# Eight-core decay attention and sparse FFN: the order of the lead-in on the load queue, on ScalarE and before the first product

## The chip, the cores and the metric

The kernel runs on all 8 cores of one Trainium2 chip, each core with its own 2048 of the 16384 rows and no exchange between cores. The time is the device time of the slowest core in microseconds. Three runs of the kernel before gave 2805.25, 2805.84 and 2806.17 us, median 2805.84. All rows below are of core 3, the slowest in the profiled execution.

## The reference, cut to what matters

Each row x of 2048 values goes through two residual layers. `ln` is layer norm over the row, `scan(z, d)` the running sum s[j] = d*s[j-1] + z[j]. The triangular matrices Wr and Wc with decays clipped to 0.9 to 1 are, applied to a row, one scan each:

```python
u  = ln(x)
a  = scan(u * w0, d0) + w1 * scan(u, d1) + bias
y  = x + ln(a)
v  = ln(y)
hh = silu(v @ w_gate) * (v @ w_up)            # 8192 wide
hh = keep_2_largest_magnitudes_of_every_4(hh)
out = y + ln(hh @ w_down)
```

## The kernel before

**Tiles.** A core's 2048 rows are 16 tiles of 128 rows (i = 0 to 15), four tiles make a group (g = 0 to 3). The attention part works on tiles with rows on partitions. Its result v is transposed and copied to vT, where a group of 512 rows is the moving operand of the products with w_gate and w_up.

**Steps of a tile.** Each has a name in the planner. ScalarE: F1 (L707, row sum of x, then the negative mean nmx), F3 (L736, u = x minus mean), F2 (L709, sum of squares, L727 and L730 logarithm and exponential to rx), R2 (L740 to L747, the same statistics of the attention result in S1), V1 (L750 to L759, the same of y), V2 (L765, normalised y as bf16 into vst), CV (L779, two copies of 1024 columns from PSUM to vT, one after each half of the transposes). VectorE, in this fixed order: C0 (L589, u times w0b), SC0 and SC1 (L595, L601, the scans), MW (L608, times w1b), TT (L612, sum), MB (L618, times rx plus bias); and YY (L625, y = x + normalised a), which needs R2. TensorE: TR (L502, 16 transposes of vst). Of vst, S1, S0 and u there is one buffer each, so F3(i) waits for SC1(i-1), and V2(i) for TR(i-1). The digit or bracket behind a step names its tile: CV(2) is CV of tile 2.

**Products.** A slot q is one chunk of 128 columns of both weight matrices for one group: 2 x 16 matmuls (L522 and L525 in turn, k = 0 to 15) into PSUM, then Silu on ScalarE (L792), a product on VectorE (L640), and after four slots the 2-of-4 mask. The first 20 slots belong to group 0 alone; the next 40 alternate between groups 0 and 1. From slot 256 on the second stage runs (L545, down). The first product of a group waits for all its copies, `s_vcp` at 8 (g+1).

**What sets the order.** Engines work strictly in the order of their lists. `plan()` runs through a made-up time with the costs in `US` and assigns each attention step to a slot: ScalarE's steps of slot q stand before Silu(q), VectorE's before its product of q, transposes before TensorE's chunk q. In this planner ScalarE takes, when free, a Silu that is due, otherwise the first step of `ACTS` that is ready for at least 0.5 (1.0 behind the first slot); a transpose is placed at the first slot that is 5.0 (`LATE`) after it is ready. What falls before the first product all has slot 0. ScalarE's resulting order between V2(0) and the first Silu is F3(2), CV(0), R2(1), V1(1), F1(4), V2(1), F3(3), F2(4), CV(1), R2(2), V1(2), F1(5), V2(2), F3(4), F2(5), CV(2), R2(3), V1(3), F1(6), V2(3), F2(6), CV(3), F3(5), R2(4).

**Loads of the lead-in.** SP issues cpk (constants), x of tile 0, dvb (the two decay values), x of tile 1, eye, x of tiles 2 and 3. POOL issues w0b, waits for x of tile 0, issues w1b and bb (bias), waits for x of tiles 1 to 3, and then starts the weight loads (L447), of which those from the third on follow SC1 and MB of the tiles. cpk and dvb count on one semaphore, `d_c`; ScalarE's first instruction (L784, which brings in a table of functions first) and VectorE's first (L577) wait for both. w1b and bb count on `d_cg`, and MW of tile 0 waits for both:

```python
elif step == MW:
    if i == 0:
        v.wait_ge(d_cg, 32)
```

Of the kernel before, what the change touches and what calls it, by code (L numbers as in the profile page):

```python
# [19 lines left out]
NT = R // 128  # L20
# [39 lines left out]
C0, SC0, SC1, MW, MB, TT, YY, F1, F2, F3, R2, V1, V2, CV, TR = range(15)  # L60
CHAIN = [C0, SC0, SC1, MW, TT, MB]
ACTS = [CV, R2, V1, V2, F3, F2, F1]

US = {C0: 2.4, SC0: 4.5, SC1: 4.5, MW: 2.4, MB: 2.4, TT: 2.5, YY: 2.7, F1: 2.6, F2: 3.3,
      F3: 2.2, R2: 3.4, V1: 3.7, V2: 2.3, CV: 2.0, TR: 1.7}
CHUNK, SILU, HMUL, MASK, LOAD = 6.93, 0.95, 0.75, 7.0, 12.0
LATE = 5.0


def plan():  # L70

    vec, sca, ten = ([[] for _ in range(NSLOT)] for _ in range(3))
    end, x_in, chunk, silu, hmul = {}, {i: 10.0 + 4.0 * i for i in range(4)}, {}, {}, {}
    nxt = [0] * 15

    def at(i, k):
        return 0.0 if i < 0 else end.get((i, k), 1e9)

    def ready(i, k):
        return {F1: max(x_in.get(i, 1e9), at(i - 1, F2)), F2: at(i, F1),
                F3: max(at(i, F1), at(i - 1, SC1)), R2: at(i, MB), V1: at(i, YY),
                V2: max(at(i, V1), at(i - 1, TR)), CV: at(i, TR),
                TR: max(at(i, V2), at(i - 1, CV)),
                C0: max(at(i, F3), at(i - 1, MB)),
                SC0: max(at(i, C0), at(i - 1, YY) if i == NG else 0.0),
                SC1: max(at(i, SC0), at(i - 1, YY)), MW: at(i, SC1), TT: at(i, MW),
                MB: max(at(i, TT), at(i, F2)), YY: at(i, R2)}[k]

    def give(table, q, i, k, t):
        end[i, k] = t + US[k]
        nxt[k] += 1
        table[q].append((i, k))
        return end[i, k]

    tp = ta = tv = 0.0
    qp = qa = qv = 0
    while nxt[CV] < NT:
        t = min(tp, ta, tv)  # L100
        if t == tp:
            g, sp = UNITS[qp // 4]
            free = qp < 3 or hmul.get(qp - 3, 1e9) <= t
            has_v = at(4 * g + 3, CV) <= t
            i = nxt[TR]
            if i < NT and ready(i, TR) + (LATE if qp else 0.5) <= t and (free or not has_v):
                tp = give(ten, qp, i, TR, t)
            elif free and has_v:
                tp = chunk[qp] = t + CHUNK
                qp += 1  # L110
            else:
                tp += 0.1
        elif t == ta:
            todo = [k for k in ACTS if nxt[k] < NT and ready(nxt[k], k) + (1.0 if qp else 0.5) <= t]
            if chunk.get(qa, 1e9) <= t and (qa < 2 or hmul.get(qa - 2, 1e9) <= t):
                ta = silu[qa] = t + SILU
                qa += 1
            elif todo:
                i, k = nxt[todo[0]], todo[0]
                ta = give(sca, qa, i, k, t)  # L120
                if k == V2 and i in X_NEXT:
                    x_in[X_NEXT[i]] = max(ta, at(i, YY) + LOAD) + LOAD
            else:
                ta += 0.1
        else:
            n = sum(nxt[k] for k in CHAIN)
            if silu.get(qv, 1e9) <= t:
                tv = hmul[qv] = t + HMUL
                qv += 1
                tv += MASK if qv % 4 == 0 else 0.0  # L130
            elif nxt[YY] < NT and ready(nxt[YY], YY) + 0.2 <= t:
                tv = give(vec, qv, nxt[YY], YY, t)
            elif n < 6 * NT and ready(n // 6, CHAIN[n % 6]) + 0.1 <= t:
                tv = give(vec, qv, n // 6, CHAIN[n % 6], t)
            else:
                tv += 0.1
    return vec, sca, ten
# [30 lines left out]
def build_core():  # L168
# [16 lines left out]
    with st:  # L185
# [77 lines left out]
        def sem(name):  # L263
            return st.enter_context(nc.semaphore(name))

        d_c = sem("d_c")
        d_eye = sem("d_eye")
        d_c0 = sem("d_c0")
        d_cg = sem("d_cg")
# [20 lines left out]
        s_vcp = sem("s_vcp")  # L290
# [26 lines left out]
        def _(y):  # L317
# [10 lines left out]
                y.dma_start(out=y_d[i * 128:i * 128 + 128, :],  # L328
                            in_=xt[x_buf(i)][:, :]).then_inc(d_y[x_buf(i)], 16)

            y.dma_start(out=cpk[:, :], in_=cpk_d[:, :]).then_inc(d_c, 16)
            load_x(0)
            y.dma_start(out=dvb[:, :], in_=dv_d[:, :]).then_inc(d_c, 16)
            load_x(1)
            y.dma_start(out=eye[:, :], in_=eye_d[:, :]).then_inc(d_eye, 16)
            load_x(2)
# [154 lines left out]
        @block.tensor  # L491
        def _(t):
            t.wait_ge(d_eye, 16)

            def transposes(i):
                t.wait_ge(s_vst, i + 1)
                for b in range(2):
                    if i:
                        t.wait_ge(s_vcp, 2 * (i - 1) + b + 1)
                    for k in range(8):  # L500
                        kk = 8 * b + k
                        tr = t.transpose(tp[b][:, k * 128:(k + 1) * 128],  # L502
                                         vst[:, kk * 128:(kk + 1) * 128], eye[:, :])
                    tr.then_inc(s_tr, 1)

            for u in range(NU):
                g, sp = UNITS[u]
                for r in range(4):
                    q = 4 * u + r
                    for i, _ in TEN[q]:  # L510
                        transposes(i)
                    n = load_of(u, r)
                    wp = wpk[BUF[n]]
                    t.wait_ge(d_wg[BUF[n]], landed(n))
                    if r == 0:
                        t.wait_ge(s_vcp, 8 * (g + 1))
                    if q >= 3:
                        t.wait_ge(s_silu, q - 2)
                        t.wait_ge(s_h, q - 2)
                    for k in range(KT):  # L520
                        mv = vT[:, (g * KT + k) * G:(g * KT + k) * G + G]
                        t.matmul(gp[q % 3], wp[:, 256 * k:256 * k + 128], mv,  # L522
                                 start=(k == 0), stop=(k == KT - 1),
                                 skip_group_check=True)
                        mm = t.matmul(pp[q % 3], wp[:, 256 * k + 128:256 * k + 256], mv,  # L525
                                      start=(k == 0), stop=(k == KT - 1),
                                      skip_group_check=True)
                    mm.then_inc(s_gu, 1)

            bank = [ps[0], ps[1]] + [x for i in range(3) for x in  # L530
                                     (gp[(NSLOT + i) % 3], pp[(NSLOT + i) % 3])]
            def down(b, sc, rt, q):

                z = bank[2 * rt + q]
                n = b * NSC + sc
                if sc == 0:
                    if b:
                        t.wait_ge(s_zc, 8 * (b - 1) + 2 * rt + q + 1)
                    elif rt == 0:
                        t.wait_ge(s_vcp, 2 * NT)  # L540
                    elif q == 0:
                        t.wait_ge(s_silu, NSLOT - 3 + rt)
                        t.wait_ge(s_h, NSLOT - 3 + rt)
                for c in range(8):
                    mm = t.matmul(  # L545
                        z, hsb[sc][:, c * G + rt * 128:c * G + rt * 128 + 128],
                        wdb[n % NWB][:, c * HD + q * 512:c * HD + q * 512 + 512],
                        start=(sc == 0 and c == 0), stop=(sc == NSC - 1 and c == 7),
                        skip_group_check=True)
                if sc == NSC - 1:  # L550
                    mm.then_inc(s_z, 1)
                elif rt == 3 and q == 1:
                    mm.then_inc(s_b, 1)

            for b in range(NB):
                last = b == NB - 1
                for sc in range(NSC):
                    n = b * NSC + sc
                    t.wait_ge(d_wb[n % NWB], 16 * (n // NWB + 1))
                    if b % 2 == 0:  # L560
                        t.wait_ge(d_hb[sc], 16 * (b // 2 + 1))
                    if last and sc >= NSC - 2:
                        continue
                    for rt in range(4):
                        for q in range(2):
                            down(b, sc, rt, q)
                if last:

                    for rt in range(4):
                        for q in range(2):  # L570
                            down(b, NSC - 2, rt, q)
                            down(b, NSC - 1, rt, q)

        @block.vector
        def _(v):
            v.wait_ge(d_c, 32)
            v.tensor_scalar_max(dvc[:, :], dvb[:, :], cpk[:, C09:C09 + 1]).then_inc(s_dvc, 1)  # L577
            v.wait_ge(s_dvc, 1)
            v.tensor_scalar_min(dvc[:, :], dvc[:, :], cpk[:, ONE:ONE + 1]).then_inc(s_dvc, 1)
# [118 lines left out]
        def _(s):  # L698
# [81 lines left out]
                           ).then_inc(s_vcp, 1)  # L780


            s.wait_ge(d_c, 32)
            s.activation(lx[:, 0:1], cpk[:, ONE:ONE + 1], AF.Ln).then_inc(s_jk, 1)  # L784
            nj += 1
            for q in range(NSLOT):
# [94 lines left out]
```

## Time and profile before

| what | value |
|---|---|
| median of three runs | 2805.84 us |
| profiled execution, device time | 2807.49 us |
| its span, core 3 (all cores: 2802.6 to 2805.9) | 2805.9 us |
| TensorE busy | 2673.1 us, 95% |
| VectorE busy | 945.6 us, 34% |
| ScalarE busy | 567.9 us, 20% |
| chain that ended last: TensorE, ScalarE, VectorE, issue, DMA | 87%, 4%, 3%, 3%, 2% |
| granted clock of TensorE, every core | 0.998 |

The span runs from the first instruction of the core to its last. "Idle before, <-releaser" behind a row says how long the engine stood still before that instruction and what let it go. In rows of stretches the columns are the stretch, its length, the busy time with the number of instructions of TensorE's matmuls, TensorE's weight loads, VectorE, ScalarE and POOL, then the granted clock, the DMA share and GB/s.

### The profile page before, as it was taken

What the parts mean: (1) busy time and instruction counts of PE and PEld (TensorE: products, weight loads), DVE (VectorE), ACT (ScalarE), POOL (GpSimd) and SP (SyncE); (2) the same over time, 40 slices, a digit from 0 to 9 for tenths busy, and PEclk for the clock granted to TensorE, in tenths of its full rate; (3) what the DMA queues carried; (4) which work ended last, traced back from release to release, by engine and by line L of the source; (5) the groups of instructions that cost most, each with busy time, mean ns of one, the idle gap of its engine ahead of it and who ended that gap; (6) DMA issues with size and microseconds to landing.
All of it is one profiled execution on the core that took longest, in us unless ns stands there. A gap on an engine that the chain in (4) does not pass through costs nothing.

```text
span 2805.9 us, 30950 instructions; the slowest of 8 cores (2802.6 to 2805.9 us)
## 1 busy us (share of the span) xinstructions
PE 2673.1 (95%) x12544; PEld 1220.0 (43%) x12544; DVE 945.6 (34%) x1058; ACT 567.9 (20%) x798; POOL 162.0 (6%) x310
## 2 busy tenths in 40 slices
PE   0399999999999999999999999999999999999997
PEld 0144444444444444444444444444444444444443
DVE  7988998323232323323232323231002002002002
ACT  5787776100000000000000000000002001001002
POOL 1001000100000001100000000000000000000000
PEclk9999999999999999999999999999999999999999
DMA  8799766655776598992743725537568567667642
GB/s 180 153 191 197 166 150 132 119 92 79 112 113 98 82 141 129 133 135 42 113 63 65 113 45 83 75 113 260 204 232 280 192 217 266 216 209 247 233 150 90
DMA packets 76668, 414.67 MB, mean 148 GB/s; under 512 B 8432, under 2 KB 8432, under 8 KB 60272
## 3 DMA queue, kind: packets, MB, share of 16 engines
q0 software_dynamic: 44064, 176.70, 39.9%
q1 hardware_dynamic: 32464, 235.98, 25.0%
q8 instruction: 102, 1.67, 0.3%
q14 instruction: 38, 0.31, 0.1%
HBM read 489.72 MB, written 100.66 MB: 210 GB/s over the span
## 4 chain that ended last, share of the span: by engine, by line
PE 87%; ACT 4%; DVE 3%; issue 3%; DMA 2%; ACTq 0%; DVEq 0%; SPq 0%
PE ps L545 31%; PE ps L522 28%; PE ps L525 28%; ACT junk L709 1%; DMA xt<-x 1%; DVE S L601 1%; ACT junk L707 1%; DVE S L612 1%; DVE S L608 1%; DMA yd<-xt 0%; DMA dvb<-dv 0%; ACT sg L792 0%; DVE S L589 0%; ACT L727 0%; DVE S L595 0%
## 5 line engine op out<-in xcount | busy, mean ns | idle before, releaser
L522 PE MATMUL ps<-vT,wpk 128*128 128x512 bf16 x4096 | 1553.8, 379 | 2.5 <-ACT vT L779 2.5
L525 PE MATMUL ps<-vT,wpk 128*128 128x512 bf16 x4096 | 1553.7, 379 | 0.0
L545 PE MATMUL ps<-wdb,hsb 128*128 128x512 bf16 x4096 | 884.2, 379 | 0.0
L522 PEld LDWEIGHTS ps<-vT,wpk 128*128 128x128 bf16 x4096 | 401.1, 98 | 485.4 <-issue 4.4
L545 PEld LDWEIGHTS ps<-wdb,hsb 128*128 128x128 bf16 x4096 | 400.8, 98 | 483.3
L525 PEld LDWEIGHTS ps<-vT,wpk 128*128 128x128 bf16 x4096 | 401.1, 98 | 482.5 <-issue 1.4
L640 DVE TENSOR_TENSOR h<-sg,ps 128x512 bf16<-128x512 f32 x256 | 175.7, 686 | 983.2 <-ACT sg L792 981.0
L792 ACT ACTIVATE sg<-ps 128x512 f32<-128x512 f32 x256 | 152.7, 597 | 1304.4 <-PE ps L525 1304.0
L838 DVE BATCH_NORM_STATS2 st6z<-zb 128x6 f32<-128x512 f32 x64 | 43.1, 689 | 680.6 <-ACT zb L820 680.6
L447 POOL DMA_DIRECT2D wpk<-gu x208 | 110.7, 537 | 1631.2 <-PE ps L525 1551.7
L820 ACT COPY zb<-ps 128x512 f32<-128x512 f32 x64 | 37.0, 583 | 704.2 <-PE ps L545 704.2
L502 PE MATMUL ps<-eye_s,vst 128*128 128x128 bf16 x256 | 20.1, 242 | 114.3 <-ACT vst L765 114.3
L661 DVE TENSOR_TENSOR habs<-habs,t 128x2048 bf16<-128x2048 bf16 x64 | 78.4, 1225 | 6.7
L664 DVE TENSOR_TENSOR h<-h,habs 128x2048 bf16<-128x2048 bf16 x64 | 78.4, 1225 | 6.7
L595 DVE TENSOR_TENSOR_SCAN S<-dvc,S 128x2048 f32<-128x2048 f32 x16 | 70.8, 4425 | 1.5
L601 DVE TENSOR_TENSOR_SCAN S<-dvc,u 128x2048 f32<-128x2048 f32 x16 | 70.7, 4417 | 0.2
L693 DVE SCALAR_TENSOR_TENSOR zb<-zb,rz,yb 128x1024 f32<-128x1024 f32 x32 | 39.6, 1280 | 89.6 <-DMA yb<-yd 89.6
L502 PEld LDWEIGHTS ps<-eye_s,vst 128*128 128x128 bf16 x256 | 18.1, 110 | 118.3 <-issue 115.9
L810 ACT ACTIVATE zb<-zb,nbz 128x1024 f32<-128x1024 f32 x32 | 35.7, 1140 | 94.1 <-DVE zb L693 93.8
L483 POOL DMA_DIRECT2D out<-zb x15 | 8.0, 536 | 746.4 <-ACT zb L810 746.4
L644 DVE TENSOR_SCALAR habs<-h 128x2048 uint16<-128x2048 uint16 x64 | 44.5, 695 | 6.7
L650 DVE TENSOR_TENSOR mx<-habs 128x1024 bf16<-128x1024 bf16 x64 | 44.3, 693 | 6.7
(55 smaller groups left out, 726.5 us busy)
## 6 DMA issues: line engine op xcount, KB each, us to landing
wdb<-wdc SPq DMA_DIRECT2D x64, 2048.0 KB, 10.4
wpk<-gu POOLq DMA_DIRECT2D x208, 512.0 KB, 14.2
hsd<-h SPq DMA_DIRECT2D x64, 512.0 KB, 9.6
wdc<-wd POOLq DMA_DIRECT2D x64, 512.0 KB, 23.4
hsb<-hsd SPq DMA_DIRECT2D x32, 1024.0 KB, 12.6
xt<-x SPq DMA_DIRECT2D x16, 1024.0 KB, 12.4
yd<-xt SPq DMA_DIRECT2D x16, 1024.0 KB, 10.5
yb<-yd POOLq DMA_DIRECT2D x16, 1024.0 KB, 19.7
```

The costliest lines, as they stand in the source:

```text
L447: p.dma_start(out=wpk[BUF[n]][:, q * HB:(q + 1) * HB], in_=gu_d[c, :, q * HB:(q + 1) * HB]).then_inc(d_wg[BUF[n]], 16)
L522: t.matmul(gp[q % 3], wp[:, 256 * k:256 * k + 128], mv, start=(k == 0), stop=(k == KT - 1), skip_group_check=True)
L525: mm = t.matmul(pp[q % 3], wp[:, 256 * k + 128:256 * k + 256], mv, start=(k == 0), stop=(k == KT - 1), skip_group_check=True)
L545: mm = t.matmul(z, hsb[sc][:, c * G + rt * 128:c * G + rt * 128 + 128], wdb[n % NWB][:, c * HD + q * 512:c * HD + q * 512 + 512], start=(s ...
L595: v.tensor_tensor_scan(S0[:, :], dvc[:, 0:1].broadcast_to([128, D]), S0[:, :], 0.0, ALU.mult, ALU.add).then_inc(s_att, 1)
L601: v.tensor_tensor_scan(S1[:, :], dvc[:, 1:2].broadcast_to([128, D]), u_[:, :], 0.0, ALU.mult, ALU.add).then_inc(s_att, 1)
L640: v.tensor_tensor(hb[:, r * G:(r + 1) * G], sg[q % 2][:, :], pp[q % 3], ALU.mult).then_inc(s_h, 1)
L644: v.tensor_scalar(habs.bitcast(U16)[:, :], hb.bitcast(U16)[:, :], 0x7FFF, None, ALU.bitwise_and).then_inc(s_msk, 1)
L650: v.tensor_tensor(mxv, hv[:, :, 0, :], hv[:, :, 1, :], ALU.max)
L661: v.tensor_tensor(h3, h3, t1[:, :].unsqueeze(1).broadcast_to([128, 4, G]), ALU.is_ge).then_inc(s_msk, 1)
L664: v.tensor_tensor(hb[:, :], hb[:, :], habs[:, :], ALU.mult).then_inc(s_hs, 1)
L792: s.activation(sg[q % 2][:, :], gp[q % 3], AF.Silu).then_inc(s_silu, 1)
```

## The change

Five edits. SP issues dvb ahead of x of tile 0, and cpk and dvb get a semaphore each; ScalarE's first instruction waits for cpk alone. The planner's arrival times of x are changed, and C0 is planned no earlier than w0b's. As long as not all four copies of group 0 are placed, ScalarE's list is chosen from `FIRST` instead of `ACTS` with a delay of 0.3 instead of 0.5; while R2 of a tile of group 0 is open, a step is held back that would overlap an R2, V1 or V2 becoming ready, and no F1 or F2 is taken once YY(2) and F3(4) are placed; from R2(3) on only the critical steps and F3(4) are taken. TensorE's first product of each group waits for the first half of the last tile's copy (`8 g + 7`), and before k = 8 for the second.

```diff
@@ -60,11 +60,13 @@
 C0, SC0, SC1, MW, MB, TT, YY, F1, F2, F3, R2, V1, V2, CV, TR = range(15)
 CHAIN = [C0, SC0, SC1, MW, TT, MB]
 ACTS = [CV, R2, V1, V2, F3, F2, F1]
+FIRST = [R2, V1, V2, F3, CV, F2, F1]
 
 US = {C0: 2.4, SC0: 4.5, SC1: 4.5, MW: 2.4, MB: 2.4, TT: 2.5, YY: 2.7, F1: 2.6, F2: 3.3,
       F3: 2.2, R2: 3.4, V1: 3.7, V2: 2.3, CV: 2.0, TR: 1.7}
 CHUNK, SILU, HMUL, MASK, LOAD = 6.93, 0.95, 0.75, 7.0, 12.0
 LATE = 5.0
+W0B_IN = 13.3
 
 
 def plan():
@@ -72,7 +74,7 @@
 
 
     vec, sca, ten = ([[] for _ in range(NSLOT)] for _ in range(3))
-    end, x_in, chunk, silu, hmul = {}, {i: 10.0 + 4.0 * i for i in range(4)}, {}, {}, {}
+    end, x_in, chunk, silu, hmul = {}, {0: 9.1, 1: 15.0, 2: 22.0, 3: 29.5}, {}, {}, {}
     nxt = [0] * 15
 
     def at(i, k):
@@ -83,7 +85,7 @@
                 F3: max(at(i, F1), at(i - 1, SC1)), R2: at(i, MB), V1: at(i, YY),
                 V2: max(at(i, V1), at(i - 1, TR)), CV: at(i, TR),
                 TR: max(at(i, V2), at(i - 1, CV)),
-                C0: max(at(i, F3), at(i - 1, MB)),
+                C0: max(at(i, F3), at(i - 1, MB), W0B_IN),
                 SC0: max(at(i, C0), at(i - 1, YY) if i == NG else 0.0),
                 SC1: max(at(i, SC0), at(i - 1, YY)), MW: at(i, SC1), TT: at(i, MW),
                 MB: max(at(i, TT), at(i, F2)), YY: at(i, R2)}[k]
@@ -111,7 +113,17 @@
             else:
                 tp += 0.1
         elif t == ta:
-            todo = [k for k in ACTS if nxt[k] < NT and ready(nxt[k], k) + (1.0 if qp else 0.5) <= t]
+            todo = [k for k in (ACTS if nxt[CV] >= 4 else FIRST)
+                    if nxt[k] < NT and ready(nxt[k], k) + (1.0 if qp else 0.3) <= t]
+            if nxt[CV] < 4 and nxt[R2] < 4:
+
+                soon = [ready(nxt[k], k) for k in (R2, V1, V2)]
+                todo = [k for k in todo if k in (R2, V1, V2)
+                        or not any(t < r < t + US[k] - 0.6 for r in soon)]
+                if nxt[YY] >= 3 and nxt[F3] > 4:
+                    todo = [k for k in todo if k not in (F1, F2)]
+            elif nxt[CV] < 4:
+                todo = [k for k in todo if k in (R2, V1, V2, CV) or k == F3 and nxt[F3] < 5]
             if chunk.get(qa, 1e9) <= t and (qa < 2 or hmul.get(qa - 2, 1e9) <= t):
                 ta = silu[qa] = t + SILU
                 qa += 1
@@ -263,7 +275,8 @@
         def sem(name):
             return st.enter_context(nc.semaphore(name))
 
-        d_c = sem("d_c")
+        d_cp = sem("d_cp")
+        d_dv = sem("d_dv")
         d_eye = sem("d_eye")
         d_c0 = sem("d_c0")
         d_cg = sem("d_cg")
@@ -328,9 +341,9 @@
                 y.dma_start(out=y_d[i * 128:i * 128 + 128, :],
                             in_=xt[x_buf(i)][:, :]).then_inc(d_y[x_buf(i)], 16)
 
-            y.dma_start(out=cpk[:, :], in_=cpk_d[:, :]).then_inc(d_c, 16)
+            y.dma_start(out=cpk[:, :], in_=cpk_d[:, :]).then_inc(d_cp, 16)
+            y.dma_start(out=dvb[:, :], in_=dv_d[:, :]).then_inc(d_dv, 16)
             load_x(0)
-            y.dma_start(out=dvb[:, :], in_=dv_d[:, :]).then_inc(d_c, 16)
             load_x(1)
             y.dma_start(out=eye[:, :], in_=eye_d[:, :]).then_inc(d_eye, 16)
             load_x(2)
@@ -513,11 +526,13 @@
                     wp = wpk[BUF[n]]
                     t.wait_ge(d_wg[BUF[n]], landed(n))
                     if r == 0:
-                        t.wait_ge(s_vcp, 8 * (g + 1))
+                        t.wait_ge(s_vcp, 8 * g + 7)
                     if q >= 3:
                         t.wait_ge(s_silu, q - 2)
                         t.wait_ge(s_h, q - 2)
                     for k in range(KT):
+                        if r == 0 and k == 8:
+                            t.wait_ge(s_vcp, 8 * (g + 1))
                         mv = vT[:, (g * KT + k) * G:(g * KT + k) * G + G]
                         t.matmul(gp[q % 3], wp[:, 256 * k:256 * k + 128], mv,
                                  start=(k == 0), stop=(k == KT - 1),
@@ -573,7 +588,8 @@
 
         @block.vector
         def _(v):
-            v.wait_ge(d_c, 32)
+            v.wait_ge(d_cp, 16)
+            v.wait_ge(d_dv, 16)
             v.tensor_scalar_max(dvc[:, :], dvb[:, :], cpk[:, C09:C09 + 1]).then_inc(s_dvc, 1)
             v.wait_ge(s_dvc, 1)
             v.tensor_scalar_min(dvc[:, :], dvc[:, :], cpk[:, ONE:ONE + 1]).then_inc(s_dvc, 1)
@@ -780,7 +796,7 @@
                            ).then_inc(s_vcp, 1)
 
 
-            s.wait_ge(d_c, 32)
+            s.wait_ge(d_cp, 16)
             s.activation(lx[:, 0:1], cpk[:, ONE:ONE + 1], AF.Ln).then_inc(s_jk, 1)
             nj += 1
             for q in range(NSLOT):
```

## Rows read from the trace of the kernel before

**Rows 1.** Waits of TensorE over the whole run (total us, times, longest):

```profile
PE ps L502 <- ACT vst L765: 114.3, 6, 53.1
```

**Rows 2.** Timeline of the first 31 us (start us, us, engine line, out<-in):

```profile
1.50 0.42 SPq L323 DMA_DIRECT2D xt<-x  x1
1.59 0.67 POOL L426 DMA_DIRECT2D w0b_s<-w0b  x1 [0.89 <-POOLq L169]
1.97 0.42 SPq L333 DMA_DIRECT2D dvb<-dv  x1
...
9.05 0.54 POOL L428 DMA_DIRECT2D w1b_s<-w1b  x1 [6.79 <-DMA xt<-x]
9.57 0.54 POOL L429 DMA_DIRECT2D bb_s<-bb  x1
13.48 1.28 ACT L784 ACT_TABLE_LOAD   x1 [13.48 <-DMA dvb<-dv]
...
15.07 1.91 ACT L707 ACTIVATE junk<-xt 128x2048 bf16<-128x2048 f32 x1
...
19.56 2.29 DVE L589 TENSOR_TENSOR S<-u,w0b_s 128x2048 f32<-128x2048 bf16 x1 [5.48 <-ACT u L736]
...
30.80 2.29 DVE L608 TENSOR_TENSOR S<-S,w1b_s 128x2048 f32<-128x2048 f32 x1
```

**Rows 3.** DMA issues of the first 120 us (size each, median us to landing):

```profile
w0b_s<-w0b POOLq DMA_DIRECT2D x1, 512.0 KB, 11.6
...
bb_s<-bb POOLq DMA_DIRECT2D x1, 512.0 KB, 18.1
...
cpk_s<-cpk SPq DMA_DIRECT2D x1, 4.0 KB, 2.0
dvb<-dv SPq DMA_DIRECT2D x1, 1.0 KB, 11.4
```

**Rows 4.** L323, issue between 1.2 and 1.8 us (tile 0's x):

```profile
DMA to landing us min/median/max: 7.0/7.0/7.0
```

**Rows 5.** Busy time by engine in stretches (stretch, length, busy, instructions):

```profile
30.80:101.11 70.31, 5.60 (x48) 4.89 (x48) 68.17 (x34) 50.94 (x67) 8.28 (x16) 1.00 1.00 189
...
122.58:127.20 4.62, 4.62 (x12) 1.62 (x13) 4.34 (x4) 3.38 (x3) 0.00 (x0) 1.00 0.02 4
127.20:131.80 4.60, 4.60 (x23) 2.12 (x22) 4.50 (x2) 1.17 (x4) 0.00 (x0) 1.00 0.00 0
```

**Rows 6.** Timeline, end of group 0, 97 to 106 us:

```profile
97.05 1.99 ACT L736 ACTIVATE u<-xt,nmx 128x2048 bf16<-128x2048 f32 x1
...
101.03 0.08 DVE L618 DVE_READ_ACCUMULATOR S<-S,rx,bb_s 128x1 f32 x1
...
101.89 1.91 ACT L779 COPY vT<-ps 128x1024 bf16<-128x1024 bf16 x2
103.69 0.21 ACT L740 ACTIVATE nma<-sa 128x1 f32<-128x1 f32 x1
```

**Rows 7.** Timeline, end of group 0, 106 to 123 us:

```profile
106.93 2.35 DVE L625 SCALAR_TENSOR_TENSOR xt<-S,ra,xt 128x2048 f32<-128x2048 f32 x1 [3.42 <-ACT ra L747]
...
112.60 0.29 ACT L759 ACTIVATE by<-nmy,ry 128x1 f32<-128x1 f32 x1
...
113.63 1.91 ACT L707 ACTIVATE junk<-xt 128x2048 bf16<-128x2048 f32 x1 [0.74 <-DMA xt<-x]
...
115.87 2.09 ACT L765 ACTIVATE vst<-xt,by,ry 128x2048 bf16<-128x2048 f32 x1
...
118.21 1.87 PE L502 MATMUL ps<-eye_s,vst 128*128 128x128 bf16 x16 [18.95 <-ACT vst L765]
...
120.53 1.91 ACT L779 COPY vT<-ps 128x1024 bf16<-128x1024 bf16 x2
...
122.58 0.59 PE L522 MATMUL ps<-vT,wpk 128*128 128x512 bf16 x1 [2.51 <-ACT vT L779]
```

**Rows 8.** Waits of TensorE from 122.5 us to the end:

```profile
PE ps L502 <- ACT vst L765: 1.7, 2, 1.3
```

## The prediction

> **What bounds the kernel now.** I read the page first: TensorE is busy 95% of the span, and its row in the 40 slices is 9 from the third slice to the last but one. Next come the waits of TensorE over the whole run [rows 1]: 114.3 us behind the write of vst (L765); another 2.51 us stand before its first product, behind the copy to vT (L779) [rows 7]. From 122.5 us on only 1.7 us of the first kind is left [rows 8]. So nearly all that TensorE loses lies before its first product at 122.58 us [rows 7]. Behind that instant it is a solid block, and whatever moves the first product moves the end by as much, unless waits come back inside the block.
>
> What sets 122.58? The timeline of the first 31 us [rows 2] and the stretches [rows 5] give three parts:
>
> - Head, 0 to 30.80 us, where w1b's multiply (L608) of tile 0 begins. ScalarE's first act, a table load at 13.48, waits for dvb. That landed at 1.97 + 11.4 = 13.4 us [rows 2, 3], behind the megabyte of tile 0's x, which was there at 1.50 + 7.0 = 8.5 us [rows 2, 4]. The reader is to see that x sat there for 5 us while a 1 KB load was awaited.
> - Middle, 30.80 to 101.11: VectorE is busy 68.17 of 70.31 us in 34 instructions [rows 5], so 0.06 us between two. It is the bound and nothing in the diff shortens it.
> - Tail, 101.11 (tile 3's MB ends, [rows 6]) to 122.58: one tile passed between ScalarE, VectorE and TensorE, 21.47 us long, of which ScalarE spends part on other tiles.
>
> **Head.** ScalarE now waits for cpk alone, landed at about 3 us by its 2.0 us [rows 3] from an issue near 1.1 us (dvb's, the next but one on the same queue, stands at 1.97). Its table load of 1.28 us is over by 4.5 us, before x is there. x is issued one SP slot later: 0.47 us, the distance between 1.50 and 1.97 [rows 2]. POOL saw x at 9.05, so tile 0's F1 begins near 9.1 to 9.5; I take 9.4. From F1 to C0 it was 19.56 - 15.07 = 4.49 us, so C0 begins at 13.9; w0b is in at 1.59 + 11.6 = 13.2 us [rows 2, 3] and dvb long before. From C0 to MW it was 30.80 - 19.56 = 11.24 us, so VectorE could begin MW at 25.1. It can't: MW of tile 0 also waits for d_cg, that is w1b and bb, and the diff leaves both behind tile 0's x on POOL. bb was issued at 9.57 and took 18.1 us [rows 2, 3]: 27.7 us. In the kernel before this wait was covered by 3.1 us; now it ends last. With x seen up to 0.47 us later bb comes at 28.1. The head gives 30.80 - 28.1 = 2.7 us, not the 5.7 that C0 gains. Bounds: 5.9 (bb in by 24.9) and 1.1 (x, then bb, late by the whole 2.0 us of a small load). I stay close to bb's own row.
>
> By the Trainium skill (DMA: Bandwidth & Descriptors, "Queues, rings and completion order") each DMA engine takes a queue's descriptors in ring order and a semaphore's increment lands after all earlier writes of that engine. The trace agrees for dvb's 11.4 us beside cpk's 2.0. The same rule makes x the one that queues now; with it in full the head is worth the lower bound just given.
>
> **Middle.** It keeps its 70.31 us if no F3 or F2 is late for VectorE. I followed the new planner rules. Up to F3(3) ScalarE's order is unchanged. Then CV(1) goes ahead of F2(4), which falls behind R2(2); after V2(2) it is F3(4), CV(2), R2(3), V1(3), V2(3), CV(3), with F2(5), F1(6) and F2(6) all behind CV(3). VectorE's order is the same as far as CV(3). Nothing among the moved steps is needed before C0(5) or MB(5), so the middle costs 0. MB(3) ends at 98.4.
>
> **Tail.** Step by step, as time after MB(3)'s end:
>
> - R2(3). Before, CV(2) ran at 101.89 behind F2(5), and R2's first instruction came at 103.69, 2.58 us after MB(3) [rows 6]. F3(4) runs 97.05 to 99.04 [rows 6], so without F2(5) the 1.9 us of CV(2) end near 101.0, just as MB(3) does. R2 starts after 0.1: 2.5 us gained. R2 to YY keeps 106.93 - 103.69 = 3.24.
> - V1(3), V2(3). by is done at 112.89, V2 starts at 115.87 because F1(6) (113.63, after 0.74 us of waiting for its x) stands between [rows 7]. Without it V2 starts 0.1 after by: 2.9 gained.
> - CV(3). Transposes to copy: 2.32 us before, since F2(6) held ScalarE [rows 7]. The 16 transposes take 1.87, half of them 0.94; with 0.15 for the release the first copy starts 1.1 after the first transpose: 1.2 gained. Bounds: 1.4, and 0.45 if it needs all sixteen.
> - First product. It waited for two copies of together 1.91 us plus 0.14 [rows 7], now for one: 0.95 gained. The second half is awaited before k = 8, that is after 16 matmuls. At the rate of the first stretch (12 in 4.62 us against 23 in the next 4.60, [rows 5]) these take 6.2 us, the second copy 0.96, so it is covered even at the fast rate (3.2 us). I give the slow start neither gain nor loss; the whole of it costs about 4.62 / 2 = 2.3 us, which bounds both.
>
> Sum of the tail: 2.5 + 2.9 + 1.2 + 0.95 = 7.5. With the head: 10.2 us, first product at 112.4.
>
> **Behind the first product.** Here something is given back. TensorE starts 10.2 us earlier, while VectorE's YY(3), from which all later tiles follow, is earlier by 2.7 + 2.5 = 5.2. So the attention steps of tiles 4 to 15 have 5.0 us less lead. The planner places each transpose in a fixed slot of TensorE's list; by my working its own lead from YY(3)'s start to the end of CV(3) falls from 17.2 to 13.8 us, so it allows for 3.4 of the 5.0. The other 1.6 are not planned for, and the trace shows waits here already: two, of 1.7 together [rows 8]. A wait paid once restores the lead of the tiles behind it, so I take 1.5, bounds 0 and 5.0.
>
> One rule of the Trainium skill speaks against the new order (ScalarE: Activation LUTs, "Table sets: the hidden batching unit"): functions of different table sets cost a load at each switch, and F2(6) and R2(4), with a logarithm each, now run after the first Silu. The load takes 1.28 us here [rows 2], so two there-and-back pairs add 5.1 us of ScalarE; by the page's figure of about 2.66 us with its drain it would be an estimated 10.6. It is ScalarE's time, off the path unless a vst is late.
>
> **The time.** 10.2 - 1.5 = 8.7 us. The profiled execution took 2807.49 us, 1.6 around a span of 2805.9, so 2798.8; the median of the runs lies 1.65 lower: **2797.1 us**, 0.31% faster. A difference under 0.2% (5.6 us) can't be told from none.
>
> **Rivals.**
>
> - Head in full: bb, with fewer bytes in flight beside x, is in by 25 us and VectorE sets the head. 3 us more: 2794. For it: POOL issues nothing else then. Against: x of tiles 1 to 3, w1b and bb are the same bytes as before. Chance 0.1.
> - Given back later: the lead of the later tiles is short by the whole 5.0 us, at the transposes that waited before, as ScalarE's added table loads are in no planned cost. 10.2 - 5.0 = 5.2: 2800.6. For it: rows 8, at zero margin. Against: both waits of rows 8 are short, and the first one paid moves TensorE back for the rest. Chance 0.15.
> - The reordering misses its target: F1(5) still precedes V2(2), and its x lands only just in time; if late, V2(2), CV(2) and with them R2(3) slip, and the 2.5 us of R2 are lost. 2799.6. Chance 0.08.
> - Slower. Place: the 12 later transposes, in TensorE's own queue with all products behind them. If each waits as long as the longest seen, 1.3 us [rows 8], that is 15.6 us against 10.2: 2811. It decides from 10.2 / 12 = 0.85 us a tile. It needs ScalarE to fall behind anew at each tile; against it, ScalarE is busy only 50.94 of 70.31 us even in the middle stretch. Chance 0.04.
> - The forecast, 0.63, by itself 2794.5 to 2800.
>
> Range for 8 in 10: 2792.5 (rival one with the start of TensorE a little quicker) to 2803 (the give-back in full, with head at its lower bound). Faster by over 0.2% needs 2800.2 or less: most of the forecast (0.6), rival one (0.1), half of the third and a little of the second, 0.81. Slower 0.04. Within 0.2%: 0.15.
>
> **What would show it.** Right: the first table load near 3 us; C0(0) near 14, and a new idle stretch of VectorE before L608 of some 3 us, released by the DMA of bb; between MB(3) and YY(3) 3.3 us; no F1 or F2 of tile 6 before CV(3); first product near 112.4 with one L779 of 1 us before it and the other beside it. Wrong: an idle VectorE between 30 and 98 us; CV(2) after MB(3)'s end; waits at L502 of more than 5 us after the first product; a wait at k = 8.

## The result

| | kernel before | changed kernel |
|---|---|---|
| median of 8 runs each | 2806.16 us | 2797.12 us |
| again, in a later job on one chip (10 and 5 runs) | 2805.74 us | 2796.27 us |
| profiled execution, device time | 2807.49 us | 2800.71 us |
| spans of the eight cores in it | 2802.6 to 2805.9 | 2793.4 to 2799.1 |

The ratio is 0.9968, 95% interval 0.9956 to 0.9981 (later job: 0.9966, 0.9953 to 0.9979). The kernel is 9.0 us or 0.32% faster.

The page of the changed kernel, line of TensorE to POOL in section 1 and the chain by engine:

```profile
PE 2677.6 (96%) x12544; PEld 1221.1 (44%) x12544; DVE 945.3 (34%) x1058; ACT 564.8 (20%) x796; POOL 162.1 (6%) x310
...
PE 95%; DVE 2%; issue 1%; DMA 1%; ACT 0%; SPq 0%; DVEq 0%; POOL 0%; ACTq 0%; POOLq 0%
```

ScalarE has gone from 4% of the chain to nearly nothing. In some executions one die was granted a lower clock than the other, as in the profiled one of the changed kernel (cores 0 and 1 had 0.81 between 118 and 148 us, cores 2 and 3 between 2760 and 2780 us, die 1 had 1.00 in both), so rows of after below are of core 7, and spans are compared over dies whose four cores all had 0.997 or more. The stretches of core 0 (first) and core 7 (second) show the first of these places (stretch, length, TensorE, weight loads, VectorE, ScalarE, POOL, clock, DMA share, GB/s):

```profile
110.00:200.00 90.00, 88.80 (x410) 40.51 (x411) 79.76 (x57) 66.62 (x86) 8.44 (x16) 0.94 0.72 138
...
110.00:200.00 90.00, 88.35 (x435) 41.59 (x436) 83.32 (x59) 70.54 (x90) 8.43 (x16) 1.00 0.82 158
```

So core 0 made 410 of TensorE's instructions there and core 7 made 435, and the spans of die 0 are 4 to 5 us longer than the 2793.4 to 2794.7 of die 1. In the later job all eight cores ended between 2793.5 and 2794.9.

**Head.** Timeline of core 7 to 31 us (start us, us, engine line), answering to [rows 2]:

```profile
1.50 0.42 SPq L345 DMA_DIRECT2D dvb<-dv  x1
1.58 0.67 POOL L439 DMA_DIRECT2D w0b_s<-w0b  x1 [0.88 <-POOLq L181]
1.97 0.89 SPq L336 DMA_DIRECT2D xt<-x  x2
2.73 1.28 ACT L800 ACT_TABLE_LOAD   x1 [2.73 <-DMA cpk_s<-cpk]
...
4.03 0.20 ACT L800 ACTIVATE lx<-cpk_s 128x1 f32<-128x1 f32 x1
...
12.65 1.91 ACT L723 ACTIVATE junk<-xt 128x2048 bf16<-128x2048 f32 x1 [8.42 <-DMA xt<-x]
13.08 0.53 POOL L441 DMA_DIRECT2D w1b_s<-w1b  x1 [10.84 <-DMA xt<-x]
13.61 0.54 POOL L442 DMA_DIRECT2D bb_s<-bb  x1
...
17.14 2.29 DVE L605 TENSOR_TENSOR S<-u,w0b_s 128x2048 f32<-128x2048 bf16 x1 [12.05 <-ACT u L752]
...
28.46 2.29 DVE L624 TENSOR_TENSOR S<-S,w1b_s 128x2048 f32<-128x2048 f32 x1 [0.18 <-DMA bb_s<-bb]
```

And the landing times (us from issue) in the same core, three by the DMA view, the last that of tile 0's x, beside [rows 3, 4]:

```profile
w0b_s<-w0b POOLq DMA_DIRECT2D x1, 512.0 KB, 10.6
...
bb_s<-bb POOLq DMA_DIRECT2D x1, 512.0 KB, 14.7
...
dvb<-dv SPq DMA_DIRECT2D x1, 1.0 KB, 2.9
...
DMA to landing us min/median/max: 10.6/10.6/10.6
```

The table load is at 2.73, as forecast. But x of tile 0, issued 0.47 us later than before, took 10.6 us instead of 7.0. F1 begins at 12.65, not at 9.4, C0 at 17.14, not at 13.9, and MW at 28.46, which is C0 plus 11.3 us. It did wait for bb, but 0.18 us and not the 3 us forecast; four of the eight cores show such a wait, of 0.18 to 0.32 us, the others none. The 28.1 forecast for MW was nearly met for a reason that isn't the one given.

**Tail.** The same core from 97 to 114 us, beside [rows 6, 7]:

```profile
96.97 1.90 ACT L795 COPY vT<-ps 128x1024 bf16<-128x1024 bf16 x2
...
99.11 0.08 DVE L634 DVE_READ_ACCUMULATOR S<-S,rx,bb_s 128x1 f32 x1
...
99.57 0.20 ACT L756 ACTIVATE nma<-sa 128x1 f32<-128x1 f32 x1 [0.70 <-DVE S L634]
...
102.80 2.35 DVE L641 SCALAR_TENSOR_TENSOR xt<-S,ra,xt 128x2048 f32<-128x2048 f32 x1 [1.20 <-ACT ra L763]
...
108.47 0.30 ACT L775 ACTIVATE by<-nmy,ry 128x1 f32<-128x1 f32 x1
108.91 2.09 ACT L781 ACTIVATE vst<-xt,by,ry 128x2048 bf16<-128x2048 f32 x1
...
111.25 1.87 PE L515 MATMUL ps<-eye_s,vst 128*128 128x128 bf16 x16 [13.97 <-ACT vst L781]
112.36 1.93 ACT L795 COPY vT<-ps 128x1024 bf16<-128x1024 bf16 x2 [1.35 <-PE ps L515]
...
113.52 0.59 PE L537 MATMUL ps<-vT,wpk 128*128 128x512 bf16 x1 [0.40 <-ACT vT L795]
```

From MB(3)'s end at 99.19 to the first product it is 14.33 us. On six cores of this run it is 14.31 to 14.34; on cores 2 and 4 the record of the first matmul is missing and the second stands at 14.70, one matmul of 0.38 us later. The kernel before had 20.6 to 21.5, counted the same way, depending on when x of tiles 5 and 6 came.

**Block of products**, from the first product on. TensorE's waits over the whole run of core 7, beside [rows 1, 8]:

```profile
PE ps L515 <- ACT vst L781: 105.7, 4, 50.8
PE ps L537 <- ACT vT L795: 0.4, 1, 0.4
```

The transposes of the first four tiles and the first product are all there is; behind 113.5 us it waits for nothing on this core, and 0.5 us on one other. Balance by medians of the eight cores: MW 30.23 to 28.50 us gives 1.7; the middle is 0.4 us longer; MB(3) to the first product, 21.1 to 14.3, gives 6.8; the first product is 8.3 us earlier (121.8 to 113.6). In spans it is 10.0 us (2804.2 to the 2794.2 of die 1), so 1.7 are gained behind the first product. The waits at the transposes, 0.5 to 1.7 us by core before, are 1.0 of it by medians. The rest, 0.7 to 0.8, is the start of the block: the first 32 matmuls took 9.0 us before and 8.2 in the changed kernel (8.2 again in its later run; medians). They come every 0.43 us at first and every 0.22 later, and before about ten came at the slow pace, now about six. Before, TensorE stood idle for 2.51 us ahead of them [rows 7], now for 0.40; whether that is the reason no run separates.

### The profile page after: what moved, and what is told of

Its sections match the earlier page's. It is cut to its first block, busy times and chain, and to the rows that moved or that the text cites. A ratio compares the mean times of both kernels' runs of the same rounds, so it can differ in the third digit from the quotient of the medians.

```text
span 2799.1 us, 31013 instructions; the slowest of 8 cores (2793.4 to 2799.1 us)
## 1 busy us (share of the span) xinstructions
PE 2677.6 (96%) x12544; PEld 1221.1 (44%) x12544; DVE 945.3 (34%) x1058; ACT 564.8 (20%) x796; POOL 162.1 (6%) x310
## 4 chain that ended last, share of the span: by engine, by line
PE 95%; DVE 2%; issue 1%; DMA 1%; ACT 0%; SPq 0%; DVEq 0%; POOL 0%; ACTq 0%; POOLq 0%
PE ps L537 32%; PE ps L540 32%; PE ps L560 31%; DMA bb_s<-bb 1%; DVE S L617 0%; PE ps L515 0%; DMA xt<-x 0%; DVE S L624 0%; DVE S L628 0%; DVE xt L641 0%; DVE S L605 0%; ACT junk L725 0%; ACT zb L826 0%; DVE zb L709 0%; DVE S L611 0%
## 5 line engine op out<-in xcount | busy, mean ns | idle before, releaser
L617 DVE TENSOR_TENSOR_SCAN S<-dvc,u 128x2048 f32<-128x2048 f32 x16 | 70.7, 4417 | 0.2
## 6 DMA issues: line engine op xcount, KB each, us to landing
wpk<-gu POOLq DMA_DIRECT2D x208, 512.0 KB, 13.9
xt<-x SPq DMA_DIRECT2D x16, 1024.0 KB, 12.5
```

The costliest lines, as they stand in the source:

```text
L617: v.tensor_tensor_scan(S1[:, :], dvc[:, 1:2].broadcast_to([128, D]), u_[:, :], 0.0, ALU.mult, ALU.add).then_inc(s_att, 1)
```

## The experiments

In the table MW and the time from MB(3) to the first product are of the profiled execution in us, medians over cores. The span is the median over all executions, of the dies chosen as said above, with their number in brackets. The last column is how far it lies under that of the kernel before in the same job, which was 2803.4 (23) for the four kernels from "load edits alone" on, 2802.5 (20) for the next four and 2803.8 (6) for the last two.

| kernel | MW of tile 0 | MB(3) end to first product | span | under before |
|---|---|---|---|---|
| before (profiled execution) | 30.2 | 21.1 | 2804.2 | |
| changed | 28.5 | 14.3 | 2794.0 (14) | |
| load edits alone | 28.7 | 20.6 | 2802.2 (9) | 1.2 |
| planner edits alone | 29.7 | 15.2 | 2797.3 (8) | 6.1 |
| half of the copy alone | 30.1 | 19.7 | 2802.3 (9) | 1.1 |
| changed, x ahead of dvb | 27.1 | 14.3 | 2792.6 (7) | 10.8 |
| changed, again | 28.6 | 14.3 | 2794.0 (10) | 8.5 |
| changed, bb awaited at MB | 28.3 | 14.3 | 2793.4 (10) | 9.1 |
| changed, w0b issued later | 27.6 | 14.3 | 2793.6 (2) | 8.9 |
| changed, x ahead of dvb and bb at MB | 24.6 | 14.3 | 2789.6 (7) | 12.9 |
| changed, transposes in the old slots | 29.1 | 14.3 | none at 0.997 | |
| before, one planner rule | 30.5 | 18.7 | 2800.7 (3) | 3.2 |

**The parts one by one.**

```diff
 # load edits alone: the kernel before with
-            y.dma_start(out=cpk[:, :], ...).then_inc(d_c, 16)
-            load_x(0)
-            y.dma_start(out=dvb[:, :], ...).then_inc(d_c, 16)
+            y.dma_start(out=cpk[:, :], ...).then_inc(d_cp, 16)
+            y.dma_start(out=dvb[:, :], ...).then_inc(d_dv, 16)
+            load_x(0)
...
-            v.wait_ge(d_c, 32)
+            v.wait_ge(d_cp, 16)
+            v.wait_ge(d_dv, 16)
...
-            s.wait_ge(d_c, 32)
+            s.wait_ge(d_cp, 16)
```

> The kernel before with the load edits alone (dvb ahead of x of tile 0, a semaphore each for cpk and dvb, ScalarE's first instruction behind cpk only). Theory: the head alone is worth what the change's own trace shows at L624, 30.8 to about 28 to 28.9 us, since x of tile 0 lands at 12 to 13 us instead of 8.5: 2 to 3 us, so about 2803.5. Rival: the head's gain in the changed kernel came through the planner's earlier arrival times, then this run is within 1 us of before.

F1, C0 and MW of core 2:

```profile
12.98 1.91 ACT L709 ACTIVATE junk<-xt 128x2048 bf16<-128x2048 f32 x1 [8.75 <-DMA xt<-x]
...
17.47 2.29 DVE L591 TENSOR_TENSOR S<-u,w0b_s 128x2048 f32<-128x2048 bf16 x1 [12.03 <-ACT u L738]
...
28.92 2.29 DVE L610 TENSOR_TENSOR S<-S,w1b_s 128x2048 f32<-128x2048 f32 x1 [0.31 <-DMA bb_s<-bb]
```

Over the cores F1 begins at 12.1 to 13.3 us and MW at 28.1 to 29.0: 1.6 us by medians. The middle is 0.4 us longer here, which leaves 1.2, and the spans say 1.2. The ratio, 1.0003 (0.9992 to 1.0014), does not tell it from no change. The head belongs to the load edits, not to the planner, but it is worth 1.2 to 1.6 us, less than the 2 to 3 that I expected.

```diff
 # planner edits alone: ACTS/FIRST, x_in, W0B_IN, 0.3 and the conditions on todo
+FIRST = [R2, V1, V2, F3, CV, F2, F1]
+    todo = [k for k in (ACTS if nxt[CV] >= 4 else FIRST) ...
...
```

> The kernel before with the planner edits alone. Theory: the tail shrinks by R2 (2.2 us), V2 (2.6 us) and the copy (1.2 us), about 6 us, and the waits behind the first product vanish (1 to 1.7 us): 6 to 7.5 us faster, about 2799. Rival (table switches, later give-back): 5 us or less, with waits at the transposes behind the first product of 1.5 us or more.

MB(3)'s end, R2(3), V2(3) and the first product on core 1:

```profile
100.72 0.08 DVE L630 DVE_READ_ACCUMULATOR S<-S,rx,bb_s 128x1 f32 x1
101.18 0.20 ACT L752 ACTIVATE nma<-sa 128x1 f32<-128x1 f32 x1
...
110.52 2.09 ACT L777 ACTIVATE vst<-xt,by,ry 128x2048 bf16<-128x2048 f32 x1
...
116.04 0.58 PE L534 MATMUL ps<-vT,wpk 128*128 128x512 bf16 x1 [1.31 <-ACT vT L791]
```

Ratio 0.9979 (0.9966 to 0.9992), which is 5.9 us, and 6.1 us by the spans: the lower end of the theory's 6 to 7.5, and more than the rival's 5. There is no wait of TensorE behind the first product on any core.

```diff
 # half of the copy alone
-                        t.wait_ge(s_vcp, 8 * (g + 1))
+                        t.wait_ge(s_vcp, 8 * g + 7)
...
+                        if r == 0 and k == 8:
+                            t.wait_ge(s_vcp, 8 * (g + 1))
```

> The kernel before with the wait for half of the copy alone. Theory: one copy of 0.95 us comes off the way to the first product and nothing else moves: 0.9 to 1.0 us faster, about 2805.2. Rival: the transposes behind it wait longer by the same 0.95 us and it is worth nothing: the first product is earlier by 0.95 us, the end is not.

From MB(3) to the first product the fastest cores took 19.65 us, where the fastest before took 20.56: 0.91 less. The ratio, 0.9998 (0.9986 to 1.0009), can't tell an edit of 1 us from none. The spans say 1.1 us (2803.4 to 2802.3), though single dies of the two overlap (2800.8 to 2803.7 against 2802.1 to 2806.4). So the first product shows the gain, and the end speaks for it rather than for the rival, by which the end would not move.

**What makes x late.** The first try was to put x back ahead of dvb.

```diff
             y.dma_start(out=cpk[:, :], ...).then_inc(d_cp, 16)
-            y.dma_start(out=dvb[:, :], ...).then_inc(d_dv, 16)
             load_x(0)
+            y.dma_start(out=dvb[:, :], ...).then_inc(d_dv, 16)
```

> The changed kernel with x of tile 0 issued ahead of dvb again (the split semaphores kept, so ScalarE still waits for cpk alone). Theory: x of tile 0 is back at 8.5 us, F1 starts near 9.1 and C0 near 13.6, but bb then ends last: w1b's multiply at 25 to 28 us by core (bb landed at 23.8 to 28.0 us in the kernel before), so 0.3 to 2 us faster than the changed kernel. Rival: x is late for another reason than its place behind dvb; then x lands at 12 us as in the changed kernel and the time is the same.

Timeline of core 0 of this kernel, issue of x, F1, C0, MW:

```profile
1.50 0.42 SPq L336 DMA_DIRECT2D xt<-x  x1
...
9.15 1.91 ACT L723 ACTIVATE junk<-xt 128x2048 bf16<-128x2048 f32 x1 [4.38 <-DMA xt<-x]
...
14.37 2.29 DVE L605 TENSOR_TENSOR S<-u,w0b_s 128x2048 f32<-128x2048 bf16 x1
...
27.38 2.29 DVE L624 TENSOR_TENSOR S<-S,w1b_s 128x2048 f32<-128x2048 f32 x1 [1.87 <-DMA bb_s<-bb]
```

F1 is at 9.15, and MW carries the mark of the wait that the prediction named: 1.87 us for bb. Over the cores F1 is at 8.0 to 9.3 and MW at 26.1 to 28.1, with a wait for bb of 1.6 to 3.3 us on seven of the eight. Ratio to the kernel before 0.9963 (0.9951 to 0.9976); the spans gain 10.8 us where the changed kernel gains 8.5, so 2.3 more, a little above the 2 us that I gave at most.

Is dvb late here because of x, behind which it is queued? x landed at 9.0 us on core 0, w0b at 13.6 and dvb at 13.75. In the six kernels that issue x first (48 cores) dvb landed 0.16 to 0.36 us behind w0b, which is on the other queue, and 2.6 to 5.6 us behind x. So it came in with the load that ended last, and not with the megabyte ahead of it in its own queue; no run holds w0b back with x first, so the cause is not shown.

Is it dvb's small packets that made x late, or the slot that x lost to w0b, which POOL issues at 1.58? With w0b held back the two part.

```diff
+            p.wait_ge(d_dv, 16)
             p.dma_start(out=w0b[:, :], in_=w0b_d[:, :]).then_inc(d_c0, 16)
```

> The changed kernel with w0b's issue on POOL held until dvb has landed (about 3.4 us instead of 1.6). Theory A: x of tile 0 is late because, one slot later, w0b's packets are in the engines' queues ahead of it and both share the engines; then x lands by about 9 to 10 us, w0b at 14 or later, C0 near 14 to 15. Theory B: x is late because of dvb's small packets in its own queue: x still lands at 12 us, C0 at 17 and w0b at 13 or later. The time by A: about 2 us faster than the changed kernel, by B the same.

Timeline of core 0, issue of w0b, F1, C0, MW:

```profile
5.09 0.67 POOL L440 DMA_DIRECT2D w0b_s<-w0b  x1 [4.39 <-DMA dvb<-dv]
9.22 1.91 ACT L724 ACTIVATE junk<-xt 128x2048 bf16<-128x2048 f32 x1 [4.98 <-DMA xt<-x]
...
16.37 2.29 DVE L606 TENSOR_TENSOR S<-u,w0b_s 128x2048 f32<-128x2048 bf16 x1 [11.26 <-DMA w0b_s<-w0b]
...
27.61 2.29 DVE L625 TENSOR_TENSOR S<-S,w1b_s 128x2048 f32<-128x2048 f32 x1
```

w0b is issued at 3.9 to 5.1 us here, later than the 3.4 that I expected. x, still behind dvb, is used at 9.22 (8.6 to 9.4 over the cores). So dvb's packets don't hold it. What does is w0b: in the changed kernel x is issued 0.39 us behind w0b and both end together at 12.2 and 12.6 us; in the kernel before it was issued 0.09 us ahead of it, landed at 8.5, and w0b at 13.2. Theory A holds in its mechanism and missed in its price: w0b comes so late now that C0 waits for it until 15.4 to 16.4, on seven of the eight cores MW then waits for bb, by 0.3 to 1.2 us (not on core 0, shown above), and the one execution's 2796.16 us are the 2796.27 of the changed kernel.

The Trainium skill (DMA: Bandwidth & Descriptors, "Queues, rings and completion order") says that each DMA engine takes the queues that it has work for in turn, packet by packet. That fits the two loads that end together. Why a lead of 0.09 us at the issue lets x land 2.5 to 5.4 us ahead of w0b stays open; that it does, the six kernels with x first show: x took 6.2 to 7.9 us and w0b 9.4 to 12.5, where x issued behind w0b took 9.9 to 11.8 in five kernels.

**Whether bb ends last.**

```diff
-            p.dma_start(out=bb[:, :], in_=bb_d[:, :]).then_inc(d_cg, 16)
+            p.dma_start(out=bb[:, :], in_=bb_d[:, :]).then_inc(d_bb, 16)
...
-                        v.wait_ge(d_cg, 32)
+                        v.wait_ge(d_cg, 16)
...
                 elif step == MB:
+                    if i == 0:
+                        v.wait_ge(d_bb, 16)
```

> The changed kernel with a semaphore of its own for bb, awaited at MB of tile 0 instead of at MW. The prediction's step (bb ends last in the head): MW begins at 25.1 us instead of 28, so 3 us faster. Rival, by the changed kernel's trace (C0 at 17.3 plus 11.24 us of VectorE is 28.6, its L624): VectorE itself is late since x is late, bb costs only 0.2 us on one core, and the time is the same within 0.3 us.

C0 and MW of core 0:

```profile
17.20 2.29 DVE L606 TENSOR_TENSOR S<-u,w0b_s 128x2048 f32<-128x2048 bf16 x1 [11.86 <-ACT u L754]
...
28.44 2.29 DVE L625 TENSOR_TENSOR S<-S,w1b_s 128x2048 f32<-128x2048 f32 x1
```

MW is again C0 plus 11.24 us, and 27.8 to 29.1 us over the cores; 2795.94 us beside 2796.27 of the changed kernel in the same job. The spans differ by 0.6 us, of which 0.4 is the middle (70.2 us here against 70.6). The step of the prediction falls in the form in which it was given, and the rival, read off the trace of the changed kernel, holds. The changed kernel beside it:

> The changed kernel once more, to stand beside the other kernels of this job on one chip. Expected: x of tile 0 seen at 12 to 13 us, L624 at 28.0 to 28.9, first product at 113.1 to 114, cores of an undisturbed die at about 2794.

F1 at 12.4 to 13.1 us, MW at 28.2 to 28.9, first product at 113.2 to 113.9, spans 2793.5 to 2794.9: as expected.

**A version that beats both.** x first and bb awaited at MB, the two diffs above together.

> The changed kernel with x of tile 0 ahead of dvb and bb awaited at MB. Theory: with x back at 8.5 us it is bb that ends last (MW at 26.1 to 28.1 in the run with x first), and with both edits MW begins at C0 plus 11.24, so 24 to 26 us: 1.5 to 2.5 us faster than x first alone, 4 to 4.5 faster than the changed kernel, cores of an undisturbed die near 2789.5 to 2790.5. Rival: something else of the lead-in (x of tiles 1 to 3, F3(1) behind F1(2)) takes its place and less than 1 us comes on top of x first.

F1, VectorE's first instruction, C0 and MW of core 0:

```profile
8.60 1.91 ACT L725 ACTIVATE junk<-xt 128x2048 bf16<-128x2048 f32 x1 [4.38 <-DMA xt<-x]
...
12.95 0.23 DVE L594 TENSOR_SCALAR dvc<-dvb,cpk_s 128x2 f32<-128x2 f32 x1 [12.95 <-DMA dvb<-dv]
...
13.46 2.29 DVE L606 TENSOR_TENSOR S<-u,w0b_s 128x2048 f32<-128x2048 bf16 x1
...
24.70 2.29 DVE L625 TENSOR_TENSOR S<-S,w1b_s 128x2048 f32<-128x2048 f32 x1
```

C0 at 13.46 and MW at 24.70 lie near the numbers that the prediction gave for a head without the wait for bb (13.9 and 25.1). 2793.07 us, ratio to the kernel before 0.9955 (0.9938 to 0.9971), 3.2 us under the changed kernel in the same job; by the median span 4.4. The slowest core decides the time, and there C0 begins only at 14.45: VectorE's first instruction waits for dvb until 13.94, and with the two clippings of the decays that is 0.5 us ahead of C0 (core 4: 14.11 and 14.62). w0b was in 0.2 us before dvb. On top of x first alone it is about 2 us. With x late, bb costs next to nothing; with x early it costs this.

**What became of the lead.** The prediction gave 1.5 us back behind the first product. The changed kernel gives back none. Put back into the slots of before:

```diff
 VEC, SCA, TEN = plan()
+OLD_TR = {4: 5, 5: 9, 6: 13, 7: 17, 8: 22, 9: 26, 10: 31, 11: 35, 12: 39, 13: 45,
+          14: 48, 15: 53}
+TEN = [TEN[0]] + [[] for _ in range(NSLOT - 1)]
+for _i, _q in OLD_TR.items():
+    TEN[_q].append((_i, TR))
```

> The changed kernel with TensorE's transposes of tiles 4 to 15 in the slots of the kernel before (tile 6: 13 instead of 14, 7: 17 for 18, 9: 26 for 27, 11: 35 for 37, 12: 39 for 41, 14: 48 for 50; the others are the same), ScalarE's and VectorE's lists as in the changed kernel. Theory: the lead that the attention steps lost is paid by later slots, not by waits; put back into the old slots, the transposes wait: tile 12's began 2.9 us before its slot in the changed kernel and would now be due 13.8 us earlier, so waits at the transposes of about 11 to 13 us in all and a time near 2808. Rival: the planner moved them for nothing, and waits stay under 3 us.

Waits of TensorE behind the first product, core 7:

```profile
PE ps L520 <- ACT vst L786: 22.7, 6, 6.9
```

Six waits, 21.6 to 23.9 us by core, and 2829.04 us. The waits are twice what I expected: paying one didn't spare the later ones. I take it that this is because ScalarE's and VectorE's steps stand between the Silus and products of their slots and so come later together with TensorE; no run separates that. Of the 32 us that this kernel is slower than the changed one, about 23 are these waits. The others are the clock, as far as 8.7 of them. On core 7 the granted clock was 0.97, 0.95 and 0.97 in the stretches from 200 to 300, 300 to 400 and 400 to 500 us, and 1.00 in those of the changed kernel run again. It fell to half, 1.2 GHz, at each of the four longest waits (2.5 to 6.9 us), during the wait or 1.2 us behind it. Of 23.9 us at half speed in all, 17.4 lie outside the waits, and half of that, 8.7 us, is lost. The changed kernel run again has none between its first product and its last. The lead was real and the later slots are what pays for it.

**Which planner rule.**

```diff
             todo = [k for k in ACTS if ...]
+            if nxt[CV] < 4 and nxt[YY] >= 3 and nxt[F3] > 4:
+                todo = [k for k in todo if k not in (F1, F2)]
```

> The kernel before with one planner rule alone: no F1 or F2 once YY(2) and F3(4) are placed and as long as CV(3) is not (ACTS, the delays and the arrival times stay). Its list has CV(2), R2(3), V1(3), V2(3), then F3(5) ahead of CV(3). Theory: R2 and V2 gain as in the run of the planner edits alone (V2(3) at about 109.5 to 110.5), but F3(5) waits for the scan of tile 4 (SC1, over at about 115 to 116), so the copy starts 2 us behind that and the first product comes near 119.5: 2 to 3 us faster than before. Rival: keeping F1 and F2 out is the whole effect, first product near 115.5 as with all planner edits.

Core 1: V2(3), the scan of tile 4, F3(5), CV(3):

```profile
111.03 2.10 ACT L767 ACTIVATE vst<-xt,by,ry 128x2048 bf16<-128x2048 f32 x1
111.58 4.40 DVE L603 TENSOR_TENSOR_SCAN S<-dvc,u 128x2048 f32<-128x2048 f32 x1
...
116.08 2.00 ACT L738 ACTIVATE u<-xt,nmx 128x2048 bf16<-128x2048 f32 x1 [2.96 <-DVE S L603]
...
117.99 1.91 ACT L781 COPY vT<-ps 128x1024 bf16<-128x1024 bf16 x2
```

V2(3) starts 9.7 us behind MB(3), as in the changed kernel. Then F3(5) stands in front of the copy and waits 2.96 us for a scan, and the first product comes at 118.4 to 120.4. So R2 and V2 are gained by the one rule that keeps F1 and F2 out. The other 3.5 us of the tail (18.7 against 15.2 with all planner edits) are F3(5) in front of the copy; among the planner edits it is the rule that behind R2(3) nothing but the critical steps is taken that keeps it away, but no run has that rule alone. The spans are 3.2 us under those of before, a little over the theory's 2 to 3.

## Why the prediction was right, and where not

The step that failed most is the give-back behind the first product: 1.5 us of loss forecast, none paid. The head was mis-sized by 1 us and reached by another way.

- ScalarE's first act at about 3 us: 2.73, as forecast.
- Head: 2.7 us forecast, 1.7 by medians, 2.4 from slowest core to slowest (31.28 to 28.87). Its two halves missed. "x is issued one SP slot later: 0.47 us" priced the moved load by its slot; it cost 3.6 us of landing as well, and stood outside even the 2.0 us that I took for the lower bound. "Now it ends last" of bb is true of four cores, by 0.18 to 0.32 us where the sign I named was some 3 us: bb is issued behind x, so it moved along and came in at 28.3, within 0.2 us of VectorE. Had x come when I thought, bb would have ended last by much more, as the run with x first shows. Both errors met at 28 us, which is luck. I also put dvb's 13.4 us down to the megabyte of x; by the landings it came in 0.2 us behind w0b, 4.9 behind x.
- Middle: 70.31 forecast, 70.7 in the changed kernel; on every core it is one idle stretch of 0.52 us ahead of tile 2's MW. The 0.4 us are there in every kernel with the load edits, except where bb has its own semaphore, and in none without them; what they are stays open.
- ScalarE's order, worked out, is the one in the trace as far as CV(3). Not behind it: R2(4) still runs before the first Silu, and the count of table loads fell from 61 to 59 where I added two pairs.
- Tail: R2(3) 2.5 us forecast, on core 3 MB(3) to R2 went from 2.58 to 0.38: 2.2. V2(3): 0.15 behind by where 2.98 were: 2.8 against 2.9. Copy: 1.11 behind the first transpose, 1.10 forecast. First product: 1.16 behind the copy's start, 1.10 forecast. In sum 7.1 on core 3 against 7.5, and 6.8 by medians.
- Second half of the copy: covered; no core shows a wait at k = 8.
- Behind the first product: 1.5 us of loss forecast, 1.7 of gain measured. The failed step is "the other 1.6 are not planned for". The lead did shrink as forecast, from YY(3) to the first product by 4.9 us on core 3 (15.65 to 10.72), 4.1 by medians. But the planner put six of the twelve transposes one or two slots of 6.9 us later, nine slots in all and 5.2 us on average, and no wait was left but 0.5 us on one core: the 1.0 us of waits there were before is gained. The other 0.7 to 0.8 is the start of the block, to which I gave "neither gain nor loss".

Against the 8.7 us forecast the profiled spans give 10.0 and the medians of the runs 9.0. In the spans the head fell short by 1.0, the middle by 0.4 and the tail by 0.7, and the block gave 3.2 more than forecast. That the sum came within 0.3 us of the medians is partly luck, since its terms missed by up to 3.2 us in opposite directions. What carried it is the tail.

## What to carry to other kernels

Price a moved DMA not by its issue slot but by whom it meets: another queue's load that was issued just behind it may now be just ahead, and here the two then landed together, tile 0's x 4 us later than before. Where a wait looks as if it would end last, ask whether its own start hangs on the thing that moves; if so, take it away only together with that. And in a lead-in with one critical tile, keep every step that isn't on its path out of the engine's list until the last handover, since the gain is the sum of all the places where one slipped between.

## What the runs showed of the hardware

- x of tile 0 (1024 KB), issued 0.09 us ahead of w0b on another queue, landed in 7.0 us and w0b (512 KB as written) in 11.6; issued 0.39 us behind it, they took 10.6 and 10.6.
- dvb, 1 KB, took 11.4 us behind x and 2.9 ahead of it (1.7 to 3.5 by core); cpk 1.6 us. Its place ahead of x costs x nothing that can be seen: 7.1 us in the run with w0b later. Behind x it landed 4.9 us after x and 0.2 us after w0b of the other queue (13.4, 8.5 and 13.2 us on core 3 before).
- In the kernel with the old slots, on core 7, the granted clock of TensorE fell from 2.4 to 1.2 GHz at four waits of 2.5 to 6.9 us; the 17.4 us of it outside the waits cost 8.7.
- A table load costs ScalarE 1.30 us from its start to the start of the function behind it (2.73 to 4.03 above; 1.28 the load itself, as in [rows 2]). Between other functions it is the same: in the kernel before, an instruction ends at 139.47, the load runs from 139.54 and the next function starts at 140.84. The Trainium skill (ScalarE: Activation LUTs, "What ACT_TABLE_LOAD costs") has about 2.66 us for a switch, 1.28 for the load and 1.38 for a drain. The load agrees; no drain of that length is seen here, and the measurement decides.
